# Attention block with adaptive norms on 8 cores: gates in single steps, rows and residual a turn earlier, late value tiles first in the last turn

**Profile.** The page is one execution under the profiler, slowest core; times in us unless marked ns, Lnnn a source line. Parts: engine busy times, 40 slices in busy tenths (PEclk is TensorE's granted clock), DMA queues, the critical chain, the costliest instruction groups (busy, mean ns, idle before and its releaser), DMA issues.

```text
span 598.6 us, 14224 instructions; the slowest of 8 cores (592.9 to 598.6 us)
## 1 busy us (share of the span) xinstructions
PE 524.7 (88%) x5374; PEld 458.1 (77%) x5374; DVE 413.7 (69%) x976; ACT 317.3 (53%) x764; POOL 308.9 (52%) x352
## 2 busy tenths in 40 slices
PE   1677499899999999999999999999986897866995
PEld 1556489799899989898988998998953694763884
DVE  4868863685588868877866964787743546777885
ACT  2446663774565357445735653663443333644875
POOL 0213456188359518933873585371379332681762
PEclk9998789999999989998999999999997798997899
DMA  7940331922501410231123014114220100000000
GB/s 216 307 145 2 93 99 37 168 54 66 105 1 37 107 37 2 72 71 37 38 72 92 6 39 105 36 20 160 72 68 2 37 2 2 1 1 1 1 1 36
DMA packets 43123, 36.63 MB, mean 61 GB/s; under 512 B 27440, under 2 KB 30000, under 8 KB 43056
## 3 DMA queue, kind: packets, MB, share of 16 engines
q1 hardware_dynamic: 43056, 35.73, 22.3%
HBM read 29.43 MB, written 0.52 MB: 50 GB/s over the span
## 4 chain that ended last, share of the span: by engine, by line
PE 71%; DVE 12%; ACT 6%; POOL 5%; issue 3%; DMA 1%; SPq 0%; DVEq 0%; POOLq 0%; ACTq 0%
PE ps_x L60 12%; PE ps_x L61 11%; PE ps_x L62 11%; PE ps_u L60 6%; PE ps_u L62 5%; PE ps_u L61 5%; PE ps_s L60 4%; PE ps_s L62 4%; PE ps_s L61 4%; ACT junk L892 2%; DMA x_in<-in_x 1%; DVE stats L1127 1%; POOL acc L1658 1%; DVE msum L1172 1%; DVE u_lo L1298 1%
## 5 line engine op out<-in xcount | busy, mean ns | idle before, releaser
L1658 POOL TENSOR_TENSOR acc<-acc,score 128x480 f32<-128x480 f32 (+14 forms) x120 | 96.3, 802 | 112.2 <-ACT score L959 107.9
L950 ACT ACTIVATE score<-ps_s,q_back 128x512 f32<-128x512 f32 (+15 forms) x128 | 62.0, 485 | 90.0 <-PE ps_s L675 61.8
L1260 DVE TENSOR_TENSOR top<-top,ps_s 128x480 f32<-128x480 f32 (+14 forms) x120 | 50.1, 417 | 51.7 <-ACT score L950 50.7
L1284 DVE TENSOR_TENSOR prob_lo<-score,prob_hi 128x512 f16<-128x512 f32 (+15 forms) x128 | 77.3, 604 | 11.1 <-ACT score L959 11.0
L60 PE MATMUL ps_x<-hT_hi,wkT_hi 128*128 128x256 f16 x256 | 70.8, 277 | 2.1 <-POOL hT_lo L1624 0.9
L61 PE MATMUL ps_x<-hT_lo,wkT_hi 128*128 128x256 f16 x256 | 70.9, 277 | 0.0
L62 PE MATMUL ps_x<-hT_hi,wkT_lo 128*128 128x256 f16 x256 | 70.9, 277 | 0.0
L61 PE MATMUL ps_x<-wv_lo,hT_hi 128*128 128x256 f16 x256 | 70.0, 274 | 0.0
L62 PE MATMUL ps_x<-wv_hi,hT_lo 128*128 128x256 f16 x256 | 70.0, 273 | 0.0
L60 PE MATMUL ps_x<-wv_hi,hT_hi 128*128 128x256 f16 x256 | 70.0, 273 | 0.0
L958 ACT ACTIVATE prob_hi<-score 128x512 f16<-128x512 f32 (+15 forms) x128 | 54.1, 422 | 11.0 <-DVE score L1278 11.0
(11 more groups left out here) (237 smaller groups left out, 1711.4 us busy)
## 6 DMA issues: line engine op xcount, KB each, us to landing
w_raw<-in_w_all SPq DMA_DIRECT2D x32, 512.0 KB, 3.9
wm<-in_w_mod SPq DMA_DIRECT2D x4, 1024.0 KB, 7.1
x_in<-in_x SPq DMA_DIRECT2D x2, 1024.0 KB, 10.7
wm<-in_w_mod SPq DMA_DIRECT2D x4, 512.0 KB, 11.1
xr<-in_x SPq DMA_DIRECT2D x2, 1024.0 KB, 17.4
gu_words<-in_gu_packed SPq DMA_DIRECT2D x1, 704.0 KB, 5.1
x_mine<-in_x_own SPq DMA_DIRECT2D x1, 512.0 KB, 5.6
x_res<-in_x_own SPq DMA_DIRECT2D x1, 512.0 KB, 3.6
```

The source lines that it names most:

```text
L950: nc.scalar.activation(tile_view(score, k), s_bank(n, k), ACT.Copy, scale=q_back[:, p:p + 1]).then_inc(s_copied, 1)
L1260: tt(top[:, :, STEP * k:], top[:, :, STEP * k:], s_bank(n, k), ALU.max).then_inc(top_step, 1)
L1284: tt(prob[1][:, at], score[:, at], prob[0][:, at], ALU.subtract).then_inc(p_lo, 1)
L1658: tt(acc[:, :, STEP * k:], acc[:, :, STEP * k:], tile_view(score, k), ALU.add).then_inc(acc_step, 1)
```

**Old kernel.**

| what | before |
|---|---|
| median of 3 runs | 600.84 us (600.3 to 603.58) |
| the profiled execution, its own time | 600.43 us |
| its span, slowest core (core 1) | 598.6 us |
| spans of the 8 cores | 592.9 to 598.6 us |
| TensorE busy | 524.7 us (88%) |
| VectorE busy | 413.7 us (69%) |
| ScalarE busy | 317.3 us (53%) |
| GpSimd busy | 308.9 us (52%) |

**Reference program.**

```python
mod = (_silu(L0_c) @ L0_wmod).reshape(L0_c.shape[0], 6, 1, -1)
sa, ca, ga, sb, cb, gb = (mod[:, 0], mod[:, 1], mod[:, 2], mod[:, 3], mod[:, 4], mod[:, 5])
ga = (2 * (ga >= 0) - 1) * jnp.maximum(jnp.abs(ga), 0.25)
gb = (2 * (gb >= 0) - 1) * jnp.maximum(jnp.abs(gb), 0.25)
h = _layernorm(x, axis=-1) * (1 + ca) + sa
x = x + ga * attention(h, W_K, W_Q, W_V, W_O)      # 16 heads of 128, causal, 2048 tokens of 512
h = _layernorm(x, axis=-1) * (1 + cb) + sb
x = x + gb * ffn(h)                                # fp4 weights, silu(gate) * up, 1408 wide, RMS norm
```

**Patch.** Turn 7 takes the copies and gates of the modulation rows in single steps, one per tile, and also the fourth row, the columns, and gating and residual of the attention sum; the output weights of the last two pairs are gated. The last turn takes tile 0, then the late tiles, then the real ones, with `sums_hi`, `sums_lo` and `late_values` in between. The order at the end of every turn, the weight copies, the squares, the tables and `down_lo` change places.

```diff
-        END: [("val", 0, 7), ("turn", 0, 0), ("sums", -1, 0), ("norm", 1, 0), ("z", -1, 0), ("spread", 0, 0), ("q", 2, 0)]}
+        END: [("val", 0, 7), ("turn", 0, 0), ("sums", -1, 0), ("z", -1, 0), ("spread", 0, 0), ("norm", 1, 0), ("q", 2, 0)]}
...
-LAST_TURN[END] = [("z", -1, 0), ("sums", -1, 0)]
-MOD_JOBS = {G - 1: {0: [("mod", G, 0)], 2: [("mod", G, 1)], 5: [("mod", G, 2)]}, G: {1: [("mod", G, 3)], 5: [("mod", G, 4)]}}
+LAST_TURN[11] = [("z", -1, 0)]
+LAST_TURN[END] = [("sums", -1, 0)]
+LAST_ORDER = [0] + list(range(REAL, KT)) + list(range(1, REAL))
+def tile_at(p, at):
+    return LAST_ORDER[at] if p == G - 1 else at
+def place_of(p, k):
+    return LAST_ORDER.index(k) if p == G - 1 else k
+MOD_JOBS = {G - 1: {0: [("mod", G, 0)], 2: [("mod", G, 1)], 5: [("mod", G, 2)], 7: [("mod", G, 3)], 10: [("mod", G, 4)]}}
+MOD_COPIES = {(G - 1, 1): 0, (G - 1, 3): 1, (G - 1, 6): 2, (G - 1, 8): 3, (G - 1, 10): 4}
+GATE_STEPS = {(G - 1, 5): (0, 0), (G - 1, 6): (0, 1), (G - 1, 7): (0, 2), (G - 1, 8): (0, 3), (G - 1, 9): (0, 4),
+              (G - 1, 10): (1, 0), (G - 1, 11): (1, 1), (G - 1, 13): (1, 2), (G - 1, 15): (1, 3), (G, 1): (1, 4)}
+GATED = 2
... TensorE, value_sums and output
-            last.then_inc(v_done, 1)
+            last.then_inc(z_made if last_tile else v_done, 1)
...
-            if part == 0:
-                pe.wait_ge(z_lo, p + 1)
+            if part == 0 or (p == G - 1 and j == 0):
+                pe.wait_ge(z_lo, p + t + 1 if p == G - 1 else p + 1)
... TensorE, the turns
-                    value_sums(i - 1, k)
-                for w in w_blocks(i, k):
-                    turn_weights(w)
+                    value_sums(i - 1, tile_at(i - 1, k))
+                if (i, k) != (G, 0):
+                    for w in w_blocks(i, k):
+                        turn_weights(w)
... ScalarE, the turns
-                    exponentials(i - 1, k + 1)
+                    exponentials(i - 1, tile_at(i - 1, k + 1))
+                if i == G and k == 9:
+                    sums_hi(i - 1, 0)
+                    sums_hi(i - 1, 1)
...
+                if MOD_COPIES.get((i, k), GATED) < 2:
+                    copy_gate(MOD_COPIES[(i, k)])
...
-                if i < G - 1 and 13 <= k < 13 + len(NORM_GROUPS[i + 1]):
-                    square(NORM_GROUPS[i + 1][k - 13])
-                for w in w_blocks(i, k):
+                if i < G - 1 and k in SQUARES_AT:
+                    for job in NORM_GROUPS[i + 1][SQUARES_AT[k]:SQUARES_AT[k] + 1]:
+                        square(job)
+                for w in w_blocks(i, k - 1):
                     weights_hi(w)
... ScalarE, behind the turns
+        act.wait_ge(warmed, 1)
+        warm_table(ACT.Sqrt)
         for w in w_blocks(G, END):
             weights_hi(w)
-        act.wait_ge(warmed, 1)
-        warm_table(ACT.Sqrt)
... warm_table(ACT.Silu) from ahead of the h2 copies to behind them
... VectorE, the turns
-                if i == G and 8 <= k < 8 + QT:
-                    gate_attention(k - 8)
-                if i == G and 10 <= k < 10 + QT:
-                    first_residual(k - 10)
+                if i == G - 1 and 12 <= k < 12 + QT:
+                    gate_attention(k - 12)
+                if i == G - 1 and 14 <= k < 14 + QT:
+                    first_residual(k - 14)
...
             if i < G:
+                overall_maxima(i)
                 values_lo(i, REAL - 1)
-                overall_maxima(i)
...
-            if i < G - 1:
-                norm_scales(i + 1, 0)
+            if i < G:
+                shift(i, 0)
             if i >= 1:
                 late_lo(i - 1)
             if i == G:
                 reciprocals(i - 1)
             if i < G:
-                shift(i, 0)
-                shift(i, 1)
+                shift(i, tile_at(i, 1))
+            if i < G - 1:
+                norm_scales(i + 1, 0)
... down_lo of the first two blocks from ahead of the second tokens to behind them
... GpSimd: gate(k) becomes gate(k, step), the same five operations, one a call
+        def gate_weight(p, j):
+            n = W_AT[("O", p)]
+            src = raw[:, n % RAW, j, :]
+            pool.wait_ge(raw_loaded[n % RAW], 16 * (n // RAW + 1))
+            pool.wait_ge(gate_ready, 1)
+            tt(src, src, gates[0][:, :], ALU.mult).then_inc(gated_o, 1)
...
+        WEIGHTS_GATED = {(G - 1, 12): (G - 2, 0), (G - 1, 14): (G - 2, 1), (G, 2): (G - 1, 0), (G, 3): (G - 1, 1)}
...
-                for _, _, part in MOD_JOBS.get(i, {}).get(k, []):
-                    if part < 2:
-                        gate(part)
-                if i == G and k in (10, 12):
-                    make_diagonals((k - 10) // 2)
+                if (i, k) in GATE_STEPS:
+                    gate(*GATE_STEPS[(i, k)])
```

More of the change, by code:

```diff
@@ L394, in tile_count @@
     def tile_count(p, k):
-        return KT * p + k + 1
+        return KT * p + place_of(p, k) + 1
     def evacuated(job):
@@ L700, in value_sums @@
         def value_sums(p, k):
+            last_tile = (p, k) == (G - 1, LAST_ORDER[-1])
             pe.wait_ge(p_lo, tile_count(p, k))
@@ L708, in value_sums @@
                     last = split_matmul(nc, z_bank()[:, j, STEP * k:], [part[:, k, j, :] for part in v16],
-                                        [tile_view(part, k)[:, j, :] for part in prob], k == 0 and j == 0, False)
+                                        [tile_view(part, k)[:, j, :] for part in prob], k == 0 and j == 0, last_tile and j == PAIR - 1)
             else:
@@ L734, in late_values @@
                     last = split_matmul(nc, z_bank()[:, j, NQ - LATE:], [w[:, p % 2, c, j, :] for w in w_v],
-                                        [part[:, c, j, :] for part in u], False, c == DC - 1 and j == PAIR - 1)
-            last.then_inc(z_made, 1)
+                                        [part[:, c, j, :] for part in u], False, p < G - 1 and c == DC - 1 and j == PAIR - 1)
+            if p < G - 1:
+                last.then_inc(z_made, 1)
         def output(p, part):
@@ L801, in _ @@
                     do(job)
+                if (i, k) == (G, 0):
+                    for w in w_blocks(i, k):
+                        turn_weights(w)
                 if i >= 1:
-                    value_sums(i - 1, k)
-                for w in w_blocks(i, k):
-                    turn_weights(w)
+                    value_sums(i - 1, tile_at(i - 1, k))
+                if (i, k) != (G, 0):
+                    for w in w_blocks(i, k):
+                        turn_weights(w)
             for job in jobs_at(i, END):
@@ L952, in exponentials @@
         def exponentials(p, k):
-            n = KT * p + k
-            act.wait_ge(shifted, n + 1)
+            act.wait_ge(shifted, tile_count(p, k))
             if p:
-                act.wait_ge(v_done, n - KT + 1)
+                act.wait_ge(v_done, KT * (p - 1) + k + 1)
             at = slice(SLOT[k], SLOT[k + 1])
@@ L962, in sums_hi @@
             if b == 0:
-                act.wait_ge(v_done, KT * (p + 1))
+                act.wait_ge(v_done, tile_count(p, KT - 1))
                 if p:
@@ L972, in late_hi, with copy_gate @@
                 act.wait_ge(out_ready, PAIR * QT * p)
-            nc.scalar.activation(z[0][:, :, :].rearrange("p h n -> p (h n)"), ps_u[:, Z_BANK, :], ACT.Copy).then_inc(z_hi, 1)
-        def copy_gate(_, part):
-            if part < 2:
-                act.wait_ge(mods_ready, part + 1)
-                nc.scalar.activation(gates[part][:, :], x_bank(("mod", G, part)), ACT.Copy).then_inc(gate_copied, 1)
+            if p < G - 1:
+                nc.scalar.activation(z[0][:, :, :].rearrange("p h n -> p (h n)"), ps_u[:, Z_BANK, :], ACT.Copy).then_inc(z_hi, 1)
+                return
+            for t in range(QT):
+                nc.scalar.activation(z[0][:, :, chunk(t)], z_bank()[:, :, chunk(t)], ACT.Copy).then_inc(z_hi, 1)
+        def copy_gate(part):
+            act.wait_ge(mods_ready, part + 1)
+            nc.scalar.activation(gates[part][:, :], x_bank(("mod", G, part)), ACT.Copy).then_inc(gate_copied, 1)
         def weights_hi(w):
@@ L1020, in _ @@
         normalise_odd(2)
-        evict = {"key": keys_hi, "val": values_hi, "qp": key_space_hi, "q": queries_hi, "tokens": block_hi, "mod": copy_gate}
+        evict = {"key": keys_hi, "val": values_hi, "qp": key_space_hi, "q": queries_hi, "tokens": block_hi}
         FIRST_SQUARES = {0: [("K", 1), ("Q", 1)], 3: [("V", 0)], 7: [("K", 2)], 8: [("Q", 2)]}
@@ L1025, in _ @@
         ROOTS_AT = {2: 3, 5: 4}
+        SQUARES_AT = {10: 0, 12: 1, 14: 2}
         for i in range(G + 1):
@@ L1044, in _ @@
                         normalise_odd(ROOTS_AT[k])
-                if i < G - 1 and 13 <= k < 13 + len(NORM_GROUPS[i + 1]):
-                    square(NORM_GROUPS[i + 1][k - 13])
-                for w in w_blocks(i, k):
+                if i < G - 1 and k in SQUARES_AT:
+                    for job in NORM_GROUPS[i + 1][SQUARES_AT[k]:SQUARES_AT[k] + 1]:
+                        square(job)
```

(83 more changed lines are left out.)

**Predicted.** The prediction took TensorE to bound the kernel overall, but to stand behind GpSimd in the last turn but one. Terms 4.7 + 4.5 + 3.1 + 3.5 + 2.5 = 18.3 us gave 582.5 us, range 575.5 to 590.

**Outcome.** The changed kernel took 569.8 us (median of 4 runs, 569.57 to 569.88), the kernel before beside it 600.83 us.

The account below looks back on a forecast made before the run.

Parts of the forecast that it names:

- The new order at the end of the earlier turns is worth little, for TensorE has other work there.: Ends of the turns before the last two: the changed order was put at little worth, 0 us in the sum.
- 4 us of the loss stay, as dependence from tile to tile; 4.7 us won in the last turn but one.: Turn 7: of 13.2 us lost behind GpSimd's gates, 4 us stay, 4.5 us go to the moved modulation row, 4.7 won.
- the columns and the lost clock behind the stretch cancel: Turn 7: the columns behind the moved row and the lost clock after the stretch about cancel, so neither was counted.
- The row, gating and residual leave the last turn: 4.5 and 3.1 us.: Last turn: the modulation row leaves the chain, 4.5 us; VectorE's gating and residual leave too, 3.1 us in two pieces.
- Copies and product run while value tiles remain: 3.5 us.: Last turn: copies u_hi, u_lo and the product behind them run while value tiles remain, estimated to win 3.5 us.
- The forecast for the last turn (11.1 us): Last turn up to the first output product: row 4.5, gating and residual 3.1, copies and product 3.5 us.
- Behind the turn 2.5 us.: After the last turn: table load of 1.28 us ahead of last weight copies, second tokens ahead of dnT_lo; 2.5 us.
- The way to the other side: Last turn at half clock longer, gated weights making GpSimd late again: 605 us; chance of slower 0.03.

**Why the prediction was wrong.**

The forecast was 18.3 us, and 31 us came. The main cause of the 31 us is that TensorE, which the kernel is bound by, no longer stands behind other engines' queues at two kinds of places: in the last turn but one behind ten gate steps of GpSimd, and at the ends of turns 1 to 4 behind three squares of ScalarE. The kernel before with the gates in single steps alone was 2.2% faster (ratio 0.9777, 0.9723 to 0.9830), 13.4 us of 600.8. Turns 2 to 6, together with the start, became 10.2 us shorter in the trace. The last turn became 10.2 us shorter as well; that this is the work moved out of it is read from the chain of the kernel before, and no run isolates it.

**"The new order at the end of the earlier turns is worth little, for TensorE has other work there."** This step failed, and it is the largest miss: turns 2 to 6 gave 9.6 us. TensorE had other work, late_values, but it takes its queue in order, and the product of the norms stood ahead in it. That product waited 1.38 us for a bank that VectorE's v_lo still read, and v_lo waited for ScalarE, which did the last square of the next weights first. Four such waits on the slowest core are 5.5 us. Behind three of them the granted clock fell as well (0.79; 0.92 and 0.87; 0.83 and 0.95 in the 8 us windows), and busy time times the missing clock makes 4.8 us: 10.3 us in all, the size of what was won.

Four runs show the cause:

- With the squares alone earlier, the kernel before took 0.984 of its time in a single run, and waited 0.32 us instead of 1.38 us at the end of turn 1. Turns 2 to 5 took 210.2 us, where on the same chip the kernel before with only its gates changed took 223.5 to 226.0 us on cores 0 to 3, and on the first chip the kernel before took 218.7 us.
- With the norm product alone put behind late_values and the spread, the kernel before was 1.1% faster (0.9893, 0.9859 to 0.9926).
- With that product put ahead again in the changed kernel, the wait came back six times (6.6 us), and the ratio went from 0.9483 to 0.9731.
- With only the squares put back in the changed kernel, 2.4 us were lost.

So either move alone removes most of the loss in the kernel before, and the gains do not add up. What the changed kernel cannot bear is the norm product ahead. The trace gives a reason, which no run isolates: VectorE there puts the maxima, 1.1 us of work, before v_lo.

No row of the forecast covers the ends of turns 1 to 4. One window there, from 156 to 164 us, shows it: TensorE was busy for 6.62 of 8 us.

The Trainium skill, in "TensorE: Matmul & The Clock Gate", section "A second HAM failure mode: psum-queue depth-cycling", tells of a kernel whose short idles between groups of matmuls made the clock fall and recover over and over. The trace agrees that short idles can cost clock, though here they come only once in about 53 us: of the idles of 1.38 us at four turn ends, three on the slowest core and 22 of 32 on all cores were followed by a fall. Two idles of 0.5 us each at the same places, or one of 0.5 and one of 0.2 us, in the kernels with the norm product behind and late squares, were followed by none.

**4 us of the loss stay, as dependence from tile to tile; 4.7 us won in the last turn but one.** Right in mechanism, too small in size: 9.7 us. The loss of 13.2 us was read rightly from three windows (10.8 us worth of full clock in 24 us). But nothing of it stayed. With the gates alone in single steps that turn took 50.6 and 49.5 us on two cores instead of 64.0 and 63.5, and TensorE did not wait once in it; that was on a chip whose clock fell to 0.81 and 0.86 in that turn without a wait. In the changed kernel it takes 54.4 us, as the fourth row (3.54 us at full clock; 4.53 us was its duration in the last turn, at a lower one) and the columns come in. The term to correct is the 4 us, which rested on no row. The forecast also let the columns and the lost clock behind the stretch cancel; no run separates them.

**The row, gating and residual leave the last turn: 4.5 and 3.1 us.** It agrees with the trace, as an amount somewhat small. The last turn became 10.2 us shorter. The chain before had 4.53 us of row, 1.87 us of columns and 4.15 us of gating and residual in four pieces, 10.55 us together. No run took these out one by one, and smaller moves in that turn (weight copies, turned weights) were not taken out either; what is shown is that with the last turn in plain order it is just as short, so the order of its tiles is not the cause.

**Copies and product run while value tiles remain: 3.5 us.** This failed: the order of the last turn is worth nothing. With tiles 0 to 15 in order again, the changed kernel took 569.1 us against 569.8 us (ratios 0.9470 and 0.9483, intervals overlapping). The chain of 4.2 us at the end was saved, and paid back inside. In the middle of the turn VectorE, which sets the pace there, takes 1.20 us for u_lo between two tiles. The windows of the changed kernel behind it, in the order of the windows above:

```profile
496.00:500.00 4.00, 2.26 (x22) 1.57 (x21) 3.88 (x6) 4.00 (x10) 3.69 (x4) 0.93 0.00 0
500.00:504.00 4.00, 3.81 (x41) 3.35 (x40) 3.93 (x9) 2.64 (x6) 2.64 (x3) 0.65 0.02 4
```

TensorE is busy for only 2.26 us of the first 4 us, and its clock is 0.65 in the next 4; in plain order it was busy for 3.54 and 4.00 us at a clock of 1.00. And the wide real tiles now come last: GpSimd's last two additions take 1.18 and 0.88 us, and the sums wait for them, while in plain order the last tiles have 16 rows a head. That this makes up the whole 4.2 us is read from the trace and not isolated. The forecast for the last turn (11.1 us) came close to the 10.2 us measured only by luck: this term stood in for moved work it had left out.

**Behind the turn 2.5 us.** 1.3 us came, 13.4 us becoming 12.2 us: the table load of 1.28 us left the chain, and the order of the second tokens and dnT_lo showed no gain beside it.

**The way to the other side**, that fewer matmuls leave TensorE at half clock for longer in the last turn and the gated weights make GpSimd late again, for 605 us, did not come: the clock in the last turn is as uneven as before, and TensorE was busy all the time from 452 to 476 us, to the end of the last turn but one, at a clock of 1.00.

**What to carry to other kernels.**

Look at every repeated boundary before calling it full: one idle of 1.4 us per turn hides in a 9 of the page's slices, but shows in the table of waits, and the granted clock behind it can cost as much again. When an engine has a long side job and others wait for its small work on every tile, spread its steps over the tiles; here the whole idle and lost clock came back. The copies and the product taken off the end of the last turn and put into its middle won nothing, by the trace because the engine that sets the pace in the middle had no room for them.

**What the runs showed of the hardware.**

On GpSimd, single-input operations on 128x512 float32 differ threefold by what they compute: multiply and add took 0.62 us, compare-and-multiply 1.95 us, max-and-multiply 1.92 us.

A short idle of TensorE, at a turn's end between stretches in which it is always busy, changed the clock often and not always. Idles of 0.9 and 1.4 us did so, two idles of 0.5 us never. This is counted over all 8 cores, a fall being a granted clock of 0.79, a mix of 2.4 and 1.2 GHz, over the 8 us from the turn's end. The chips are told apart by the time that the kernel before took on them.

| idle at the turn's end, us | kernel | chip | ends | falls |
|---|---|---|---|---|
| 1.4 | before | 600.8 us | 32 | 22 |
| 1.4 | before, gates in single steps | 611.6 us | 32 | 17 |
| 1.4 | changed, norm product ahead | 611.6 us | 16 | 5 |
| 0.9 | changed, norm product ahead | 611.6 us | 32 | 10 |
| 0.5 and 0.5 | before, norm product behind | 611.6 us | 32 | 0 |
| 0.5 and 0.2 | changed, squares back | 601.0 us | 32 | 0 |
| 0.3 | before, squares earlier | 611.6 us | 16 | 0 |
| none | changed | 600.8 us | 48 | 0 |

And chips differ: one ran the kernel before in 611.6 us, two in 600.8 and 601.0 us. On the slow one a turn in which TensorE never waits (turn 6, with the squares earlier, core 1) took 54.3 us against 51.9 us: TensorE was busy for 8.00 of 8 us in every window of it, and yet the granted clock was 0.84 and 0.81 from 396 to 412 us, where it was 1.00 throughout the same turn on the first chip.
